# The last residual added by the gather itself, in a graph network kernel

### What is the reference?

```python
def layer(h, params):
    W, b, g, beta = params
    h = h * norm_out
    agg = jax.ops.segment_sum(h[src], dst, num_segments=n)
    agg = agg * norm_in
    out = agg @ W + b
    out = _layer_norm(out, g, beta)
    out = jax.nn.gelu(out, approximate=False)
    return (out, None)
h, _ = jax.lax.scan(layer, features, (Ws, bs, ln_g, ln_b))
...
x = _layernorm(x + h, axis=-1)
```

### What does the change do?

The indirect DMA of a tile now has x's tile in `agg_t` as its destination and adds the gathered row to what lies there (`compute_op=ALU.add`). The row buffers, VectorE's additions and their semaphore `f_sum` go. GpSimd waits until all of x is in before the first gather, and each gather then waits until the gather eight tiles earlier has landed. VectorE takes the statistics of a tile as soon as its gather has landed.

```diff
             def gather(t, n):
                 if t >= FS:
-                    pool.wait_ge(f_sum, t - FS + 1)
-                g.indirect_dma_start(out=rows[0:n, t % FS, :], out_offset=None, in_=hbuf[:, :],
-                                     in_offset=bass.IndirectOffsetOnAxis(ap=idx_f[0:n, t:t + 1], axis=0))\
-                 .then_inc(hf_in[t % FS], 16)
-
+                    pool.wait_ge(hf_in[t % FS], 16 * (t // FS))
+                g.indirect_dma_start(out=final_rows(t, n), out_offset=None, in_=hbuf[:, :],
+                                     in_offset=bass.IndirectOffsetOnAxis(ap=idx_f[0:n, t:t + 1], axis=0),
+                                     compute_op=ALU.add).then_inc(hf_in[t % FS], 16)
+
+            pool.wait_ge(x_in, 16 * (QUADS - 1 + FULL % GX + 1))
             for t, n in TILES[0:FS]:
                 gather(t, n)
...
-            def add(t, n):
+            def spread(t, n):
                 dve.wait_ge(hf_in[t % FS], 16 * (t // FS + 1))
-                own = final_rows(t, n)
-                v.tensor_tensor(own, own, rows[0:n, t % FS, :], ALU.add).then_inc(f_sum, 1)
-
-            def spread(t, n):
-                dve.wait_ge(f_sum, t + 1)
                 v.bn_stats(f_stats[0:n, t % FS, :], final_rows(t, n)).then_inc(f_st, 1)
...
-            dve.wait_ge(x_in, 16 * (QUADS - 1 + FULL % GX + 1))
-            add(*TILES[0])
             for t, n in TILES:
-                if t < FULL:
-                    add(*TILES[t + 1])
+                spread(t, n)
                 if t > 0:
                     mean(*TILES[t - 1])
-                spread(t, n)
```

### Where does the old version spend its time?

The page is one execution under the profiler, slowest core; times in us unless marked ns, Lnnn a source line. Parts: engine busy times, 40 slices in busy tenths (PEclk is TensorE's granted clock), DMA queues, the critical chain, the costliest instruction groups (busy, mean ns, idle before and its releaser), DMA issues.

```text
span 1584.1 us, 29285 instructions
## 1 busy us (share of the span) xinstructions
PE 1145.1 (72%) x6235; PEld 870.7 (55%) x6235; DVE 879.1 (55%) x2152; ACT 534.6 (34%) x853; POOL 837.6 (53%) x1023
## 2 busy tenths in 40 slices
PE   7865377797696796877986897779967899991000
PEld 7643123665665675656655665666657766661000
DVE  6645677454454363464563365436644346666786
ACT  5232220332332333223333332433333433331445
POOL 1754200645455455446457465655556746665885
PEclk9655568888898897898898898999989999996555
DMA  0950000713514416226126323541155675445999
GB/s 7 355 188 2 2 1 14 212 47 128 166 58 153 127 73 192 81 94 209 50 85 208 99 80 113 182 143 73 74 167 180 197 274 213 154 159 173 314 318 304
DMA packets 98038, 224.52 MB, mean 142 GB/s; under 512 B 14496, under 2 KB 14496, under 8 KB 97968
## 3 DMA queue, kind: packets, MB, share of 16 engines
q0 software_dynamic: 34432, 104.72, 22.5%
q1 hardware_dynamic: 57200, 107.52, 19.1%
q10 hardware_dynamic: 6336, 11.54, 1.9%
HBM read 137.91 MB, written 85.82 MB: 141 GB/s over the span
## 4 chain that ended last, share of the span: by engine, by line
PE 57%; DMA 13%; POOL 8%; issue 8%; DVE 7%; ACT 3%; DVEq 1%; ACTq 1%; POOLq 1%; SPq 0%
PE ps_y L1219 12%; PE ps_a L1199 10%; PE ps_y L1220 10%; PE ps_y L1224 10%; DMA rows<-h_rows,slot 8%; PE ps_y L1215 4%; POOL rows L507 4%; POOL rows L456 3%; PE ps_a L1114 2%; DMA rows<-h_rows,idx_f 2%; DVE agg_t L606 2%; ACT agg_t L957 2%; PE ps_a L1180 1%; DMA h_rows<-rows 1%; DMA w_raw<-in_bs 1%
## 5 line engine op out<-in xcount | busy, mean ns | idle before, releaser
L1199 PE MATMUL ps_a<-sel,rows 128*128 128x128 f32 x2560 | 371.4, 303 | 181.2 <-DMA rows<-h_rows,slot 125.6
L1199 PEld LDWEIGHTS ps_a<-sel,rows 128*128 128x128 f32 x2560 | 341.9, 213 | 212.3 <-issue 210.1
L464 POOL TENSOR_TENSOR s_lo<-agg_t,s_hi 128x512 fp32r<-128x512 f32 x168 | 216.7, 1292 | 295.6 <-ACT s_hi L999 295.6
L456 POOL DMA_INDIRECT rows<-h_rows,slot x290 | 278.3, 960 | 157.7 <-issue 114.3
L994 ACT ACTIVATE agg_t<-ps_a 128x508 f32 x320 | 190.4, 595 | 389.6 <-PE ps_a L1199 371.8
L1219 PE MATMUL ps_y<-w_hi,s_hi 128*128 128x512 f32 x672 | 289.1, 430 | 8.2 <-ACT s_hi L999 8.2
L788 DVE TENSOR_SCALAR sel<-iota,by_tile 128x128 f32<-128x128 f32 x344 | 123.8, 364 | 286.2 <-PE ps_a L1199 208.4
L1220 PE MATMUL ps_y<-w_lo,s_hi 128*128 128x512 f32 x672 | 270.8, 403 | 0.0
L861 DVE BATCH_NORM_STATS2 small<-ps_y 128x6 f32<-128x512 f32 x168 | 117.5, 699 | 171.2 <-PE ps_y L1224 170.1
L1224 PE MATMUL ps_y<-w_hi,s_lo 128*128 128x512 f32 x672 | 184.5, 397 | 0.0
L1219 PEld LDWEIGHTS ps_y<-w_hi,s_hi 128*128 128x128 f32 x672 | 130.0, 193 | 73.8 <-issue 50.9
(11 more groups left out here) (209 smaller groups left out, 1286.1 us busy)
## 6 DMA issues: line engine op xcount, KB each, us to landing
h_rows<-rows SPq DMA_DIRECT2D x124, 256.0 KB, 2.0
h_rows<-agg_t SPq DMA_DIRECT2D x1, 20480.0 KB, 59.2
out<-agg_t SPq DMA_DIRECT2D x78, 256.0 KB, 4.9
agg_t<-in_x SPq DMA_DIRECT2D x19, 1024.0 KB, 6.3
h_rows<-rows ACTq DMA_DIRECT2D x44, 256.0 KB, 3.3
w_raw<-in_Ws SPq DMA_DIRECT2D x32, 256.0 KB, 3.0
rows<-h_rows,slot POOLq DMA_INDIRECT x290, 3.8
rows<-in_ln_g SPq DMA_DIRECT2D x8, 256.0 KB, 3.7
```

What stands on the lines that cost most here:

```text
L456: g.indirect_dma_start(out=rows[:, k, :], out_offset=None, in_=table[:, :], in_offset=bass.IndirectOffsetOnAxis(ap=slot[:, k:k + 1], axis=0))\
L464: g.tensor_tensor(s_lo[:, k, :, :], agg_t[:, :, bass.ds(c * P, P)], s_hi[:, k, :, :].bitcast(f32), ALU.subtract).then_inc(lo_ok, 1)
L1199: m = mm(ps_a[k % GS][:, b, :], rows[:, k, b * P:(b + 1) * P], sel[:, k % GS, :], start=True, stop=True)
```

### How long did it take before?

| | before |
|---|---|
| median of the runs | 1589.11 us |
| the profiled execution's own time | 1585.84 us |
| its span | 1584.1 us |
| PE, busy share of the span | 72% |
| DVE | 55% |
| ACT | 34% |
| POOL | 53% |
| mean granted clock of PE | 0.832 |

### What was expected?

In the last pass GpSimd's gathers and the DMA engines were taken as close to full: 36 us for the third stream plus some unhidden issue time, less 15 us, about 28 us more, so 1617 us, range 1583 to 1665 us.

### Faster or slower?

Slower: a run takes 2.0% more time than it did.

The changed kernel takes 1619.79 us in the median of 8 runs (1617.13 to 1621.83), where the kernel before took 1587.89 us beside it. The ratio is 1.0204, with a 95% interval from 1.0189 to 1.0219: slower by about 32 us. The profiled execution took 1617.67 us, with a span of 1615.9 us.

A forecast was written before the change was run, and what follows sets the result against it.

The forecast's parts named there:

- Where the change acts and what it removes: Last pass, first gather at 1441 us to span end: 54.4 us of VectorE additions go, at most about 12 us back.
- quicker issues on GpSimd: The 79 gathers of the last pass: perhaps 0.1 us less each, if the 1047 ns mean fell to 0.95 us.
- 3.0 us of waits: GpSimd's idle time before gathers that ended with a VectorE addition, 3.0 of 29.7 us, claimed to be lost.
- a shorter tail: After the last gather: the tail was to lose one or two VectorE additions of 0.69 us.
- The DMA engines' third stream: Gathers' queue, 71 us: x's rows are read as well as written; 36 us more if 1.5 times, 71 us if doubled.
- a tenth of the stage free: DMA engines in the last stage: some 15 us free to absorb the added work.
- the DMA share of 0.95: Stretch 1520 to 1540 us: DMA engines busy for 0.95 of it, read as running close to full.
- The longer issue: GpSimd's 79 gathers: 0.3 us more each to describe one more stream, 24 us, in parallel with the engines' share.
- The other way out: Rival: adding costs DMA engines and issue nothing, x being on chip; about 1580 us; chance of faster 0.13.

### Why the time came out where it was forecast, and which steps behind it did not hold

**The main cause.** The last pass is paced by GpSimd, which issues its 79 gathers one behind the other. An indirect DMA that adds holds it for 1566 ns where a plain one held it for 1047 ns in the kernel before: 41 us more over 79. With the addition taken out of the gathers and all else of the change kept, the issue took 964 ns and the kernel 1572.91 us, 0.9932 of the kernel before, against 1.0204 with it. With the addition kept and nine tenths of the output's stores left out, the issue still took 1566 ns and the ratio was 1.0195. With the addition kept and a pause of 0.58 us on GpSimd behind each gather, the kernel took 41 us more still, in the one run of it. So it is GpSimd's time, and not that of the transfers.

**Where the change acts and what it removes: right in its size.** The forecast held that VectorE's additions, 54.4 us, were off the path, and that their absence and that of the waits for them would bring at most 12 us: 7.9 us of quicker issues on GpSimd, 3.0 us of waits, and a shorter tail. With plain copies in the adding gathers' place, and no additions by VectorE, the kernel was 10.8 us faster than before, 7.7 us of it in GpSimd's chain (117.7 us in place of 125.4 us); the other 3 us lie ahead of the last pass and are unexplained. Of the three parts only the first was there. The issues gave 6.6 us, as their mean fell from 1047 to 964 ns. The waits gave nothing: the 11 gaps that ended with an addition were 0.19 to 0.31 us long, as nearly all of GpSimd's gaps in the pass are. The tail gave nothing either: the part behind the last gather was 17.5 us there and 17.8 us before.

Why the issues got quicker is in the trace of the kernel before. The 21 of its 79 gathers that start 0.07 to 0.44 us into an addition of 0.69 us take 1.07 to 1.53 us, and none of the others takes over 1.09 us; the excess of the 21 over 0.95 us is 6.5 us, all of the gain. The Trainium skill, SBUF — State Buffer, section Who interferes with whom, has it that a VectorE instruction with two inputs in SBUF contends with a GpSimd instruction that reads SBUF; the same section infers that such an addition leaves descriptor generation alone. The additions have two inputs in SBUF, and these gathers, which read their row numbers from SBUF, agree with the first statement and go against the inference: here the measurement decides. The changed kernel has no such additions either, and this relief hides part of the cost: against the run with plain gathers the adding issues cost 47.5 us (123.7 less 76.2).

**The DMA engines' third stream: this is the step that failed.** The forecast took 36 us from it, half as much again on the 71 us of the gathers' queue, and called a tenth of the stage free, 15 us, to absorb it. The queue's time did grow, by more than that: to 122 us, 1.7 times. But it was not on the path. With nine tenths of the stores left out the engines' share from 1520 to 1540 us fell from 1.07 to 0.82, and the kernel kept its time; and a pause of 0.58 us behind each adding gather came out in full, 41 us after the gaps it closed. The reading that misled was the DMA share of 0.95, taken as a sign of engines near their limit. The run with plain gathers had 1.02 in that stretch and was the fastest of all. What pace the transfers would allow if adding issues were as quick as plain ones, no run shows.

**The longer issue: named, but too small and in the wrong place.** The forecast gave an adding issue 0.3 us more, 24 us in all, and let most of it hide behind the DMA engines' share. It was 0.52 us against the mean of before and 0.60 us against the quiet issues, and nothing hid it. The trace of the kernel before had said where it belongs: the issues (82.7 us), the 17 powers among them (1.1 us each, 18.7 us) and GpSimd's gaps of mostly 0.2 to 0.3 us (20.4 and 3.0 us) fill 124.8 us of the 125.4 us from the first gather to the last one's end. An engine that goes from instruction to instruction like this set the pace here, whatever the DMA share said.

**The sum.** 1617 us was forecast, 28 us over the 1589.11 us of before, and 1619.79 us measured, 32 us over the 1587.89 us beside it, but the forecast came by two terms that don't hold, 36 - 15 for the transfers and some 7 for issues, in place of one that does: 38.2 us on GpSimd's chain, less 4.7 us behind it, less 1.8 us of an earlier start. The forecast has no term for the start, and for the part behind the last gather only the one or two additions of 0.69 us that were to go. The start was earlier because the last layer's last store was issued 3.1 us earlier (1434.15 against 1437.24), in a part that the change doesn't touch. The part behind the last gather goes with the pace: it was 17.5 and 17.8 us in the two kernels whose gathers follow each other quickly (about 1.3 us from start to start), and 12.1 to 14.0 us in the four with about 1.8 us or more. In the two quick ones the chain that ended last leaves GpSimd for the transfer of the third last gather (7.4 and 8.4 us); in the changed kernel it leaves for that of the last but one, and in the other three it stays on GpSimd until the last gather has been issued. So with slower issues the transfers lag less behind them. The agreement in time is partly luck. The other way out, that the addition costs neither the engines nor the issue anything (1580 us), fell with the first adding issue, which took 1.67 us with no other gather ahead of it.

The Trainium skill, DMA: Bandwidth & Descriptors, section SWDGE vs HWDGE vs iDMA, says that an accumulating DMA can be issued by GpSimd alone, whose cores compute the descriptors in software. The trace agrees as far as the place goes: the longer issue, 1566 ns in place of 964 ns, is one of GpSimd. What in it takes longer is not shown.

### What carries over to other kernels?

Moving an addition from VectorE into an indirect DMA doesn't make it free: it puts about 0.5 to 0.6 us per gather of 128 rows of 2 KB on GpSimd, so it could pay only where GpSimd has gaps and VectorE has none. An addition left on VectorE isn't free for GpSimd either: here it made 21 of 79 gathers up to 0.6 us longer. Before judging which of two full units sets the pace, look at the order of time: the one that goes from instruction to instruction with nothing but its own issue gaps is the first to suspect. To separate the two, take load from one at a time, as with fewer stores, or add a pause of known length to the other. And a wait counts as a loss only where it is longer than the gap that the engine leaves anyway.

### What did the runs show of the hardware?

- A DMA share near or above 1.0 was no limit here. It was 1.07 at 253 GB/s with adding gathers, 0.82 at 122 GB/s with most stores left out, and 1.02 at 317 GB/s with plain ones. Nor did the time of one queue's packets shrink with the load beside it: those of the adding gathers took 122 us beside all stores and 135 us with nine tenths of the stores left out.
- A plain gather's issue that starts 0.07 to 0.44 us into a VectorE addition of two 128x512 tiles in SBUF takes 1.07 to 1.53 us in place of 0.95 us (21 gathers of the kernel before). Of the gathers that start outside an addition, many of them beside statistics that read one tile, none takes over 1.09 us. The longer issues end 1.50 to 1.60 us behind the addition's start.
- Adding gathers move one row per packet, plain ones two. Both kernels have 2528 packets under 512 B in the stage for two queues with 79 transfers each, so 16 for each transfer, or 1264 for the gathers. The gathers' queue has 6272 packets before, so 5008 with data for 10,000 rows, and 11264 after, so 10,000. The Trainium skill, in the same section of DMA: Bandwidth & Descriptors, puts a packet at 4096 B at most by preference, which is two of these rows of 2048 B, as the plain gathers show. No run shows whether the doubled number of packets, the second stream or something else makes GpSimd's issue longer.
- The record of a short GpSimd instruction behind an adding gather begins inside the gather's record: the 128x1 power had a mean of 580 ns behind plain gathers and 1168 ns behind adding ones, while the pace of the gathers grew by 0.52 us. Pace is read from start to start, not from such means.
